# Elementwise products of a chunk in four instructions instead of two

**Trace summary.** How to read it: one execution, slowest core, us unless ns; L and a number is a source line. 1 busy time by engine, 2 the same in 40 slices (tenths; PEclk the granted TensorE clock), 3 DMA queues, 4 the chain that set the end, 5 groups by cost and what they waited for, 6 DMA issues and landing times.

```text
span 295.4 us, 4223 instructions
## 1 busy us (share of the span) xinstructions
PE 246.3 (83%) x1431; PEld 149.5 (51%) x1431; DVE 170.1 (58%) x339; ACT 148.4 (50%) x329; POOL 185.7 (63%) x176
## 2 busy tenths in 40 slices
PE   0007578979968969979999999999999999989996
PEld 0002324535524527646646455566666457569965
DVE  4765456466565757358464665656755764865111
ACT  0000203365665575764775595574685596595110
POOL 3777777777777777777777777778777760000000
PEclk9999969979999979999999999999999999999999
DMA  7845585486476485486476476477576576300000
GB/s 233 275 120 162 140 243 171 129 245 184 125 251 179 128 246 181 126 245 184 130 232 189 133 240 180 130 222 204 137 229 179 142 236 195 92 2 0 2 0 0
DMA packets 36083, 47.57 MB, mean 161 GB/s; under 512 B 7062, under 2 KB 28146, under 8 KB 35934
## 3 DMA queue, kind: packets, MB, share of 16 engines
q1 hardware_dynamic: 29082, 41.13, 44.9%
q0 software_dynamic: 5504, 2.61, 6.3%
q10 hardware_dynamic: 1476, 3.57, 3.5%
HBM read 29.23 MB, written 5.15 MB: 116 GB/s over the span
## 4 chain that ended last, share of the span: by engine, by line
PE 36%; DMA 9%; SPq 8%; ACT 2%; DVE 2%; issue 1%; DVEq 0%
PE ps_h L289 15%; DMA ops<-spill 9%; SPq L255 7%; PE ps_g L321 5%; PE ps_f L327 4%; PE ps_f L334 3%; DVE z L545 2%; PE ps_t L299 1%; SPq L261 1%; PE ps_f L342 1%; PE ps_f L341 1%; PE ps_g L348 1%; PE ps_f L348 1%; PE ps_f L343 1%; PE ps_x L307 1%
## 5 line engine op out<-in xcount | busy, mean ns | idle before, releaser
L278 POOL DMA_INDIRECT xg<-table_in,idx x172 | 185.4, 1078 | 55.8 <-issue 52.1
L545 DVE TENSOR_TENSOR z<-ops 117x384 f32<-117x384 f32 (+1 forms) x308 | 146.5, 541 | 93.7 <-DMA ops<-spill 54.4
L289 PE MATMUL ps_h<-z,w_pair 117*64 117x384 f32 (+1 forms) x616 | 144.4, 523 | 44.8 <-DVE z L545 44.8
L289 PEld LDWEIGHTS ps_h<-z,w_pair 117*64 117x64 f32 x616 | 57.1, 142 | 121.9 <-DVE z L545 82.3
L444 ACT COPY hx<-ps_t 128x384 f32<-128x384 f32 (+1 forms) x22 | 10.4, 472 | 87.9 <-PE ps_t L299 85.9
L321 PE MATMUL ps_g<-xdiag,hx 128*103 128x156 f32 x256 | 37.8, 296 | 1.3 <-ACT gram_x L461 1.2
L321 PEld LDWEIGHTS ps_g<-xdiag,hx 128*103 128x103 f32 x256 | 34.0, 169 | 1.7 <-ACT gram_x L461 1.4
L452 ACT COPY xdiag<-ps_x 32x234 f32<-32x234 f32 x80 | 27.8, 348 | 0.7
L457 ACT COPY gram_g<-ps_g 64x240 f32<-64x240 f32 (+1 forms) x43 | 24.6, 571 | 3.1 <-PE ps_g L321 2.5
L458 ACT COPY gram_g<-ps_g 64x228 f32<-64x228 f32 (+1 forms) x43 | 23.6, 548 | 0.5
L460 ACT COPY gram_x<-ps_g 39x240 f32<-39x240 f32 x38 | 21.8, 573 | 0.4
(11 more groups left out here) (64 smaller groups left out, 83.7 us busy)
## 6 DMA issues: line engine op xcount, KB each, us to landing
ops<-spill SPq DMA_DIRECT2D x63, 351.0 KB
ops<-xg SPq DMA_DIRECT2D x84, 117.0 KB
spill<-xg SPq DMA_DIRECT2D x42, 117.0 KB
xg<-table_in,idx POOLq DMA_INDIRECT x172, 3.2
ops<-xg SPq DMA_DIRECT2D x21, 96.0 KB
w_c<-w_c_in ACTq DMA_DIRECT2D x1, 1280.0 KB, 6.3
w_t<-w_t_in ACTq DMA_DIRECT2D x2, 512.0 KB, 8.9
w_f<-w_f_in ACTq DMA_DIRECT2D x1, 640.0 KB, 7.6
```

What stands on the lines that cost most here:

```text
L278: gp.indirect_dma_start(out=xg[:, c % XG_SLOTS, n * D:(n + 1) * D], out_offset=None, in_=table, in_offset=bass.IndirectOffsetOnAxis(ap=idx ...
L289: mm = pe.matmul(ps_h[s * J:(s + 1) * J, c % 2, 0:half], w_pair[:, t, :], z[:, (TILES * c + t) % Z_SLOTS, s * half:(s + 1) * half], start= ...
L545: dv.tensor_tensor(z[:, k % Z_SLOTS, cols], ops[:, c % 2, a, cols], ops[:, c % 2, b, cols], ALU.mult).then_inc(z_made, 1)
```

**Old kernel.**

- time of the profiled execution: 297.29 us
- its span on the core: 295.4 us
- TensorE matmul busy: 246.3 us (83%)
- VectorE busy: 170.1 us (58%)
- ScalarE busy: 148.4 us (50%)
- GpSimd busy: 185.7 us (63%)
- granted TensorE clock, mean: 0.977 of full

**Reference program.**

```python
e = jnp.stack([tbl_f[ids[:, f]] for f in range(39)], axis=1)   # 512 x 39 x 32
# _cin_layer(h0, h, W):
jnp.einsum('bid,bjd,ijk->bkd', h0, h, Wr)
conv1 = _cin_layer(x, x, W1)              # 128 outputs
hidden1, final1 = conv1[:, :64, :], conv1[:, 64:, :]
conv2 = _cin_layer(x, hidden1, W2)
z = jnp.sum(jnp.concatenate([final1, conv2], axis=1), axis=2)
h = jnp.concatenate([z, dense_ctx], axis=1)
h = jnp.maximum(h @ W_top1 + b_top1, 0.0)
h = jnp.maximum(h @ W_top2 + b_top2, 0.0)
y = h @ W_top3
```

**Change tried.** Each half of a product is made as two instructions of a quarter of the columns. The count that the waits of TensorE and SyncE compare with is doubled; TensorE's matmuls stay as they are, of half of the columns.

```diff
+CUTS = 2
...
-                    sp.wait_ge(z_made, 2 * TILES * (c - 1))
+                    sp.wait_ge(z_made, CUTS * 2 * TILES * (c - 1))
...
-                    pe.wait_ge(z_made, 2 * (TILES * c + t) + s + 1)
+                    pe.wait_ge(z_made, CUTS * (2 * (TILES * c + t) + s + 1))
...
-                half = COLS[c] // 2
-                for s in range(2):
-                    cols = slice(s * half, (s + 1) * half)
+                part = COLS[c] // (2 * CUTS)
+                for s in range(2 * CUTS):
+                    cols = slice(s * part, (s + 1) * part)
                     dv.tensor_tensor(z[:, k % Z_SLOTS, cols], ops[:, c % 2, a, cols], ops[:, c % 2, b, cols],
                                      ALU.mult).then_inc(z_made, 1)
```

**Effect.** The kernel now needs 11.5% more time.

The change makes the kernel slower: 332.31 us (328.5 to 337.11, 4 runs) against 296.23 us (294.61 to 297.39, 4 runs) of the kernel before on the same chip. The ratio is 1.115, with a 95% interval of 1.108 to 1.122; it is taken from the fast runs, so without the one of 337.11 us.

The account below looks back on a forecast made before the run. The prediction took GpSimd's gathers to set the pace until about 242 us. A gain of 5.5 us there less 0.8 on VectorE, perhaps four let through by TensorE's slack, gave 291.3 us, 8 times in 10 between 287.5 and 297.

Parts of the forecast that it names:

- the gathers win 5.5 us: GpSimd's gathers: shorter waits and closer starts beside VectorE's block save about 0.3 us a chunk, over some 19 chunks 5.5 us.
- That the gathers set the pace: GpSimd: its 172 gathers, busy 185.4 us and hardly ever waiting for other engines, set the pace until about 242 us.
- The small loss on VectorE: VectorE's blocks: a half costs 0.54 instead of 0.47 us; with the small chunk's, about 0.8 us reaches the end.
- That a gather waits only for the end of the running multiplication: Gathers starting while VectorE works: with instructions half as long, the first wait falls from about 0.24 to 0.14 us.
- The rival that the prediction named: Gathers slowed by VectorE's busy time, not instruction length: they lose some 2 us, time 297.5 us; no separate chance given.

**Why the prediction was wrong.**

**The cause.** The kernel became slower because about once a chunk a gather, started while VectorE runs an unbroken chain of 192-column multiplications, is held until the chain ends. 19 such gathers cost 42.8 us beyond their undisturbed time; the gathers grew from 185.4 to 219.2 us of busy time, and these 33.8 us are nearly all of the 35.5 us by which the profiled span grew. Where the prediction had the gathers win 5.5 us, they lost 33.8. With the same quarters and a pause of VectorE before each product the gathers took 174.3 us and the kernel 288.21 us, which shows that neither the number of instructions nor VectorE's busy time is to blame, but the missing gaps.

**That the gathers set the pace: right.** The prediction put the whole kernel on GpSimd's gathers until about 242 us. In every kernel that was run the time follows their busy time. With the quarters and a pause of VectorE before each product, 174.3 us of gathers gave 288.21 us; with three multiplications of 256 columns a product, 179.0 gave 291.70; with quarters in the first two products of a chunk only, 182.2 gave 294.57; with the quarters and one pause a chunk, 191.6 gave 306.17; with quarters in the last five products only, 216.7 gave 331.01; the change itself, 219.2, gave 332.31. The time less the busy time stays between 110 and 115 us.

**The small loss on VectorE: right.** The prediction worked out from 384 and 128 columns that a multiplication of 192 starts every 0.27 us, and let 0.8 us of the slower block reach the end. The trace has 20 of 192 columns in 5.46 us where ten of 384 took 4.78, and TensorE's product matmuls of the last full chunk take 6.90 us instead of 6.14. From the start of the last gather to the end the kernel after takes 56.4 instead of 54.7 us, 1.7 us more. The other 1.0 us was not in the prediction: the last full chunk's block of five products starts 11.3 instead of 10.3 us after that point. Why its operands came later was not followed up.

**That a gather waits only for the end of the running multiplication: right before the change, wrong after it. This is the step that failed.** Before, a gather that started inside a block of 384-column multiplications lost at most 0.4 us. The prediction took from this a rule for all lengths: it is let in at the next end of an instruction, and halving the instructions halves the wait. With 192 columns the first two gathers of a chain do follow it (1.08 and 1.04 us in one block), and the 153 gathers that are not stuck lose 5.4 us in all, where the 172 of before lost 14.4. But the next often misses every one of the ends up to the end of the chain. With 256 columns the rule held throughout: gathers 179.0 us, none over 1.5 us, 291.70 us (one run). So the mechanism that was forecast to gain is real, and its gain was buried under a hand-over that was only ever seen at one length.

The Trainium skill bears on this, in "SBUF — State Buffer", section "Who interferes with whom": a VectorE instruction with two inputs in SBUF takes its second one through a read interface that GpSimd shares, and contends with a GpSimd instruction that reads SBUF. The Trainium skill, in the same page's section "SBUF: two separate sides", calls the shared pair an exclusive lock that whoever starts first keeps for the whole instruction. The multiplications have two such inputs, and the gathers read their row numbers from SBUF. The trace before agrees: a gather inside a block waited for the end of one instruction, at most 0.4 us. The trace after does not go by it, and there the measurement decides: a gather was held for 3.53 us beyond its 1.00, past a dozen ends of instructions.

**The rival that the prediction named: wrong too.** It said that the gathers suffer from how long VectorE is busy, with 297.5 us. VectorE's multiplications were busiest of all, 179.0 us, in the kernel whose gathers were fastest, the one with a pause before each product.

**What stays open.** Why the gap between two multiplications of 256 or 384 columns lets a gather in and that between two of 192 often does not, and why mostly the third gather of a chain is the one that is held, no run shows. The traces narrow it down. Every held gather starts 0.08 to 0.10 us before a multiplication of a running chain does; but of the 39 that start at such a point in the kernel after only 19 are held, and of 52 with 256 columns none. Nor are 384 columns always enough for a gather that is already held: with quarters in the last five products only, the next chunk sometimes followed at once with its 384-column multiplications; two held gathers passed the end of one of these as well, and one was let in just where they began. That the shared read interface is what the gather waits for is the Trainium skill's account; the runs show the waiting and what ends it.

**What to carry to other kernels.**

Where GpSimd issues indirect transfers that set the pace, look at the single gathers in the timeline beside VectorE's two-input instructions, not only at their mean: a long one that ends a fixed time after VectorE falls idle is being held. Before cutting VectorE's work into shorter instructions, make sure that its chains are broken somewhere, or keep the pieces long enough: here 256 columns were harmless (291.70 us, one run) and 192 cost 36 us. A deliberate wait of VectorE for its own last result, once a product, costs it time (179.0 instead of 167.5 us busy) but pays off when another engine sets the pace: it turned 332.31 us into 288.21 us.

**What the runs showed of the hardware that was not expected.**

- A chain of 192-column float32 multiplications, a start every 0.27 us, held single gathers for up to 3.5 us in the kernel after (4.53 us instead of 1.00), and for 4.9 us with one pause a chunk (5.88 us). A chain of 256 columns, a start every 0.34 us, held none for more than 0.27 us (the longest took 1.26).
- In 60 of 61 cases a held gather ends 0.86 to 0.88 us after VectorE's chain pauses, be it at a wait for a transfer or at a wait for VectorE's own last result of less than 0.2 us beyond the usual start. The one other case ends 0.87 us after a 192-column multiplication that 384-column ones follow at once.
- A held gather starts 0.08 to 0.10 us before the next start of VectorE. At such a point 19 of 39 were held with 192 columns, and none of 52 with 256.
- Waiting for its own product once every four multiplications brought the gathers from 1078 ns in the kernel before the change to 1013 ns each, with an undisturbed one at 0.99 us, and the kernel to 2.9% under the time before.
